# Scale and shift by the modulation rows moved from GpSimd to VectorE in the mix of an adaptive-layernorm block

## The chip, the cores and the metric

One core of a Trainium2 chip runs the whole block in one launch. The metric is the device time of that launch in microseconds. Five engines share the core's on-chip memory (SBUF): TensorE (PE in the profile) multiplies and transposes into PSUM, VectorE (DVE) and GpSimd (POOL) do elementwise work and statistics, ScalarE (ACT) does activations and evictions from PSUM, and SyncE (SP) issues the DMA transfers. Each engine runs its own instructions in the order of the program and waits on semaphores for the others.

## The reference

The input x is 4096 tokens by 256 features. A modulation row is made from a condition vector: mod = silu(c) @ wmod, cut into six rows of 256 (sa, ca, ga, sb, cb, gb). Then

```
h = layernorm(x) * (1 + ca) + sa
x = x + ga * attention(h)                # 16 heads, rope, causal
h = layernorm(x) * (1 + cb) + sb         # the change is here
x_attn = (layernorm(h) * ln_scale + ln_bias) @ attn_w.T + attn_b + h
out = gelu(experts(x_attn) @ next_w.T + next_b)     # 8 experts by position
x = x + gb * out
```

In the kernel mod_bc holds the six rows, copied to all 128 partitions; columns 4D to 5D hold 1 + cb, columns 3D to 4D hold sb.

## The kernel before

The program has four stages, each a block of its own that begins when the engines are through with the one before: the projection (queries, keys, values), the attention (most of the time, ordered by a planner), the mix, and the experts. The change lies in the mix, function mix_block.

The mix takes the 4096 tokens in 8 chunks of 512 (4 tiles of 128 tokens). For one chunk the steps are: attention output oc is turned by TensorE (L1138, 8 transposes) and taken to oT by ScalarE (L1205); TensorE multiplies it by wo_g (L1156, 16 matmuls); VectorE adds the input and writes x1 (L1271, two instructions, one for each PSUM bank) and takes the mean and variance (L1257, L1263; k = 0); POOL makes the inverse deviation and the shift (inverse_std, L1305 to L1315); ScalarE normalises to xn (L1197, four instructions); POOL multiplies xn by 1 + cb and adds sb, which gives h2 (L1330, L1334, each on 128 partitions by 1024). Then h2 is normalised a second time: VectorE's statistics of h2 (k = 1), POOL's inverse_std, ScalarE's xn. In parallel TensorE turns h2 (L1138) for the residual h2T. The second xn is turned, scaled to x3T (L1212), and multiplied by w_a (L1182), and VectorE adds bias and residual (L1287), which writes the token columns for the experts.

These steps are spread over 10 slots. In slot off, TensorE does in order: the wo product of chunk off; the turn of the second xn of chunk off-2; the turn of oc of chunk off+1; the turn of h2 of chunk off-1; the w_a product of chunk off-2. VectorE does: residual add and first statistics of chunk off; second statistics of chunk off-1; the w_a sum of chunk off-2. ScalarE does: x3T of off-2, oT of off+1, h2T of off-1, first xn of off, second xn of off-1. POOL does: first inverse_std of off, second of off-1, then h2 of chunk off. Slots 2 to 7 contain all of this (slot 7 lacks the turn of oc, as there is no chunk 8); slots 0, 1, 8 and 9 fill and empty the line. h2 and xn have two buffers each, by the parity of the chunk. After the last slot POOL makes the low part of the first expert's weights.

Semaphores that the change touches: xn_done[0] counts the tiles of the first xn, xn_done[1] of the second; scaled counts chunks whose scale is done (ScalarE waits for it before it overwrites an xn buffer); h2_done counts chunks of h2, and TensorE's turn and VectorE's second statistics wait for it; h2_ps counts turns of h2.

Of the kernel before, what the change touches and what calls it, by code (L numbers as in the profile page):

```python
# [25 lines left out]
P = 128  # L26
S = 4096
D = 256
# [6 lines left out]
TILES = CW // P  # L35
HALF = D // P
# [27 lines left out]
FREE = 1  # L64
# [241 lines left out]
def begin(engine, *semaphores):  # L306

    for s in semaphores:
        engine.sem_inc(s, FREE)


def alone(engine, passed):

    engine.sem_inc(passed, 1)
# [728 lines left out]
def mix_block(nc, sem, bank, ctx, a, x1, xaT, e):  # L1043
# [4 lines left out]
    def sb(name, shape, dt=F32):  # L1048
        return ctx.enter_context(nc.sbuf_tensor(name, shape, dt))
# [15 lines left out]
    xn = sb("xn2", [P, 2, 2, TILES, D])  # L1065
    h2 = sb("h2", [P, 2, TILES, D])
# [7 lines left out]
    st_done, mv_done, var_done, rstd_done, xn_done = (  # L1074
        [sem(f"m_{name}{k}") for k in range(2)] for name in ("st_done", "mv_done", "var_done", "rstd_done", "xn_done"))
    mean_done, shift_done = ([sem(f"m_{name}{k}") for k in range(2)] for name in ("mean_done", "shift_done"))
    scaled, h2_done = sem("m_scaled"), sem("h2_done")
    h2_ps, x3_ps, h2T_ev, x3T_ev, at_ps, xa_done = (sem("h2_ps"), sem("x3_ps"), sem("h2T_ev"), sem("x3T_ev"),
                                                    sem("at_ps"), sem("xa_done"))
# [3 lines left out]
    def there(i, off):  # L1083
        return not isinstance(i, int) or 0 <= off < CHUNKS

    def slots(engine, slot):

        for s in range(2):
            slot(0, s)
        with engine.Fori(0, 2) as i:  # L1090
            for off in (2, 3):
                slot(i, off)
        for s in range(6, SLOTS):
            slot(0, s)

    with nc.Block() as block:
# [151 lines left out]
        @block.vector  # L1248
        def _(dve):
            begin(dve, x1_done, xa_done)  # L1250
            dve.wait_ge(w_in, 48)

            def moments(k, i, off, src):

                par = off % 2
                for t in range(TILES):
                    nc.vector.bn_stats(stats[:, k, par, t, :], src(t)).then_inc(st_done[k], 1)  # L1257
                for t in range(TILES):
                    dve.wait_ge(st_done[k], TILES * (i * 2 + off) + t + 1)
                    if t == 0 and off >= 2:  # L1260
                        dve.wait_ge(shift_done[k], i * 2 + off - 1)
                    alone(dve, passed_dve)
                    nc.vector.bn_aggr(mv[:, k, par, t, :], stats[:, k, par, t, :]).then_inc(mv_done[k], 1)  # L1263

            def slot(i, off):
                par, last = off % 2, (off - 1) % 2
                if there(i, off):
                    dve.wait_ge(x_in[par], 16 * (i + off // 2 + 1))
                    for b in range(2):
                        dve.wait_ge(wo_ps, 2 * (i * 2 + off) + b + 1)  # L1270
                        nc.vector.tensor_tensor(  # L1271
                            x1[:, bass.ds((i * 2 + off) * TILES + 2 * b, 2), :],
                            bank(WO_BANKS[b]).rearrange("p (t d) -> p t d", t=2),
                            xs[:, par, 2 * b:2 * b + 2, :], ALU.add).then_inc(x1_done, 1)
                    dve.wait_ge(x1_done, FREE + 2 * (i * 2 + off) + 2)
                    alone(dve, passed_dve)
                    tile = lambda t: x1[:, bass.ds((i * 2 + off) * TILES + t, 1), :].rearrange("p o d -> p (o d)")
                    moments(0, i, off, tile)
                if there(i, off - 1):
                    dve.wait_ge(h2_done, i * 2 + off)  # L1280
                    moments(1, i, off - 1, lambda t: h2[:, last, t, :])
                if there(i, off - 2):

                    dve.wait_ge(h2T_ev, HALF * (i * 2 + off - 1))
                    for m in range(HALF):
                        dve.wait_ge(at_ps, FREE + HALF * (i * 2 + off - 2) + m + 1)
                        nc.vector.scalar_tensor_tensor(  # L1287
                            out=xaT[:, bass.ds(i * 2 + off - 2, 1), m, :].rearrange("p o s -> p (o s)"), in0=bank(O_BANKS[m]),
                            scalar=ab_col[:, m:m + 1], in1=h2T[:, par, m, :], op0=ALU.add, op1=ALU.add)\
                            .then_inc(xa_done, 1)  # L1290

            slots(dve, slot)

        @block.gpsimd
        def _(pool):
            nc.gpsimd.memset(half_neg[:, :], -0.5).then_inc(half_set, 1)
            pool.wait_ge(half_set, 1)

            def inverse_std(k, i, off):
                par = off % 2  # L1300
                pool.wait_ge(mv_done[k], TILES * (i * 2 + off + 1))
                if off >= 2 or (k == 1 and off >= 1):
                    pool.wait_ge(xn_done[k], (FREE if k else 0) + TILES * (i * 2 + off - 1))
                alone(pool, passed_pool)
                nc.gpsimd.tensor_scalar(var_e[:, k, par, :], mv[:, k, par, :, 1], EPS, None, ALU.add)\  # L1305
                    .then_inc(var_done[k], 1)
                nc.gpsimd.tensor_scalar(mean_n[:, k, par, :], mv[:, k, par, :, 0], -1.0, None, ALU.mult)\
                    .then_inc(mean_done[k], 1)
                pool.wait_ge(var_done[k], i * 2 + off + 1)
                nc.gpsimd.tensor_tensor(rstd[:, k, par, :], var_e[:, k, par, :], half_neg[:, :], ALU.pow)\  # L1310
                    .then_inc(rstd_done[k], 1)
                pool.wait_ge(mean_done[k], i * 2 + off + 1)
                pool.wait_ge(rstd_done[k], i * 2 + off + 1)
                alone(pool, passed_pool)
                nc.gpsimd.tensor_tensor(shift[:, k, par, :], mean_n[:, k, par, :], rstd[:, k, par, :], ALU.mult)\  # L1315
                    .then_inc(shift_done[k], 1)

            def slot(i, off):
                par = off % 2
                if there(i, off):  # L1320
                    inverse_std(0, i, off)
                if there(i, off - 1):
                    inverse_std(1, i, off - 1)
                if there(i, off):

                    pool.wait_ge(xn_done[0], TILES * (i * 2 + off + 1))
                    if off >= 2:
                        pool.wait_ge(h2_ps, HALF * (i * 2 + off - 1))
                        pool.wait_ge(xn_done[1], FREE + TILES * (i * 2 + off - 1))
                    nc.gpsimd.tensor_tensor(  # L1330
                        h2[:, par, :, :], xn[:, 0, par, :, :],
                        a["mod_bc"][:, 4 * D:5 * D].unsqueeze(1).broadcast_to([P, TILES, D]), ALU.mult).then_inc(scaled, 1)
                    pool.wait_ge(scaled, i * 2 + off + 1)
                    nc.gpsimd.tensor_tensor(  # L1334
                        h2[:, par, :, :], h2[:, par, :, :],
                        a["mod_bc"][:, 3 * D:4 * D].unsqueeze(1).broadcast_to([P, TILES, D]), ALU.add).then_inc(h2_done, 1)

            slots(pool, slot)

            for h in range(HALF):  # L1340
                pool.wait_ge(e["w1_hi"], h + 1)
                nc.gpsimd.tensor_tensor(e["w1_p"][1][:, h, :], e["w1_s"][:, h, :], e["w1_p"][0][:, h, :].bitcast(F32),
                                        ALU.subtract).then_inc(e["w1_lo"], 1)
            for n, ks in enumerate(K_HALVES):
                pool.wait_ge(e["w2_hi"], n + 1)
                nc.gpsimd.tensor_tensor(e["w2_p"][1][:, ks, :], e["w2_s"][:, ks, :], e["w2_p"][0][:, ks, :].bitcast(F32),
                                        ALU.subtract).then_inc(e["w2_lo"], 1)
# [334 lines left out]
```

## Time and profile before

| | us |
|---|---|
| median of 3 runs (1954.59 to 1958.3) | 1956.01 |
| profiled execution | 1959.48 |
| its span, first to last instruction | 1957.5 |
| the mix within it, from 1640.60 to 1742.10 | 101.5 |
| TensorE busy, whole span | 1847.3 |
| VectorE busy, whole span | 1657.9 |
| ScalarE busy, whole span | 1376.6 |
| POOL busy, whole span | 243.4 |

The profile is one execution. An engine that is busy has an instruction running; matmuls overlap each other, so TensorE's busy time isn't its peak rate. The trace gives each instruction its start and its duration, and, in brackets, how long the engine was idle before it and which instruction of which engine released it. Times below are counted from the start of the span. The granted clock is the part of TensorE's full clock that it was given in a stretch.

### The profile page before, as it was taken

To read this page: it belongs to the slowest core of one execution; us is meant where nothing else is said; L and a number is where in the kernel's file an instruction comes from. 1 tells how busy PE (TensorE), PEld (TensorE's weight loads), DVE (VectorE), ACT (ScalarE), POOL (GpSimd) and SP (SyncE) were. 2 spreads that over 40 slices of the span, in tenths; PEclk is the share of its full clock that TensorE was granted. 3 is DMA by queue.
4 is the path that set the end of the run, shared out by engine and by line. 5 is a ranking of instruction groups with operands and counts; after the bars stand their busy time and mean duration, and the time that the engine had idled before them with its cause. 6 is when DMAs were issued, how large, how long until landed. Compare 5 with 4: busy or idle time off the path is not lost. (4 is left out here: it accounts for less than half of the span.)

```text
span 1957.5 us, 37056 instructions
## 1 busy us (share of the span) xinstructions
PE 1847.3 (94%) x13224; PEld 965.8 (49%) x13224; DVE 1657.9 (85%) x2905; ACT 1376.6 (70%) x2739; POOL 243.4 (12%) x219
## 2 busy tenths in 40 slices
PE   7847999999999999999999999999999997989998
PEld 4525443443545444453544445444444424658886
DVE  5977999999999999989999998899999701648886
ACT  3422666668687788878787887877788895765553
POOL 4730000000000000000000000000000002754442
PEclk9975899999999999999999999999999998989999
DMA  5862000000103000000300000010000004213330
GB/s 170 240 176 85 27 19 19 19 19 1 38 11 91 10 10 10 9 11 2 91 10 10 9 10 7 7 34 10 2 2 2 2 1 146 76 52 98 107 107 33
DMA packets 58715, 87.10 MB, mean 44 GB/s; under 512 B 9428, under 2 KB 31444, under 8 KB 58552
## 3 DMA queue, kind: packets, MB, share of 16 engines
q1 hardware_dynamic: 58552, 84.89, 14.9%
q8 instruction: 106, 1.74, 0.4%
q14 instruction: 57, 0.47, 0.1%
HBM read 58.19 MB, written 20.97 MB: 40 GB/s over the span
## 5 line engine op out<-in xcount | busy, mean ns | idle before, releaser
L968 DVE TENSOR_REDUCE mx<-banks 128x1 f32<-128x512 f32 (+3 forms) x2304 | 1317.2, 637 | 77.5 <-PE banks L876 36.6
L938 ACT ACTIVATE prob<-banks 128x512 f32<-128x512 f32 (+3 forms) x2304 | 1116.7, 611 | 297.8 <-PE banks L860 198.0
L876 PE MATMUL banks<-k_aug,q_aug 48*128 48x512 f32 (+3 forms) x2304 | 698.8, 442 | 34.1 <-POOL later_h L1006 28.7
L860 PE MATMUL banks<-q_aug,k_aug 52*128 52x512 f32 (+3 forms) x2304 | 703.4, 444 | 21.5 <-ACT prob L938 10.0
L860 PEld LDWEIGHTS banks<-q_aug,k_aug 52*128 52x128 f32 x2304 | 326.3, 189 | 534.7 <-ACT prob L938 413.8
L913 PE MATMUL banks<-prob,v_all 128*17 128x512 f32 (+3 forms) x4608 | 574.3, 572 | 0.0
L876 PEld LDWEIGHTS banks<-k_aug,q_aug 48*128 48x128 f32 x2304 | 332.1, 191 | 102.9 <-ACT prob L938 40.4
L1015 POOL CAST nm_p<-nm 128x16 fp32r<-128x16 f32 x32 | 6.8, 211 | 1388.8 <-DVE nm L974 1388.8
L913 PEld LDWEIGHTS banks<-prob,v_all 128*17 128x17 f32 x4608 | 77.6, 95 | 171.7 <-issue 122.4
L867 PEld LDWEIGHTS banks<-later_h,id_h 64*128 64x128 f32 x1024 | 123.4, 191 | 5.6
L884 PEld LDWEIGHTS banks<-id_h,later_h 64*128 64x128 f32 x1024 | 123.2, 196 | 4.5
L867 PE MATMUL banks<-later_h,id_h 64*128 64x128 f32 x1024 | 124.1, 257 | 0.0
L884 PE MATMUL banks<-id_h,later_h 64*128 64x128 f32 x1024 | 123.2, 260 | 0.0
L1560 DVE TENSOR_TENSOR hid_lo<-hid,hid_hi 128x512 fp32r<-128x512 f32 x64 | 56.7, 911 | 22.7 <-ACT hid_hi L1498 21.8
L982 DVE RECIPROCAL l_inv<-banks 128x16 f32<-128x16 f32 x32 | 7.9, 245 | 76.7 <-PE banks L901 76.7
L693 PE MATMUL banks<-hT,w_qk 128*128 128x512 f32 x128 | 59.0, 616 | 1.9 <-ACT hT L619 1.9
L471 POOL TENSOR_TENSOR rest<-qk,cs 128x1024 f32<-128x1024 f32 x16 | 53.6, 3369 | 32.1 <-ACT qk L629 32.1
L1498 ACT ACTIVATE w_hi<-w_s 128x1024 fp32r<-128x1024 f32 x28 | 28.0, 1051 | 41.9 <-PE banks L1389 41.9
L1389 PE MATMUL banks<-xe_hi,w_hi 128*128 128x512 f32 x128 | 51.1, 399 | 3.2 <-DVE xe_lo L1551 3.2
L945 ACT ACTIVATE small_rows<-banks 8x512 f32<-8x512 f32 x32 | 18.4, 575 | 50.3 <-PE banks L893 50.3
L1389 PE MATMUL banks<-xe_lo,w_hi 128*128 128x512 f32 x128 | 51.4, 401 | 0.0
L1523 ACT ACTIVATE hid<-banks,b_s 128x512 f32<-128x512 f32 x64 | 43.8, 687 | 10.3 <-PE banks L1389 8.5
(117 smaller groups left out, 1444.2 us busy)
## 6 DMA issues: line engine op xcount, KB each, us to landing
parts_scratch<-p SPq DMA_DIRECT2D x64, 256.0 KB, 4.2
w_s<-in_w SPq DMA_DIRECT2D x16, 1024.0 KB, 5.7
xs<-in_x SPq DMA_DIRECT2D x16, 512.0 KB, 4.7
q_aug<-parts_scratch SPq DMA_DIRECT2D x64, 128.0 KB, 2.5
k_aug<-parts_scratch SPq DMA_DIRECT2D x64, 128.0 KB
cs<-in_rope SPq DMA_DIRECT2D x8, 512.0 KB, 5.9
q_aug<-parts_scratch SPq DMA_DIRECT2D x64, 64.0 KB, 2.5
k_aug<-parts_scratch SPq DMA_DIRECT2D x64, 64.0 KB
```

Source lines behind the costliest of these rows:

```text
L471: nc.gpsimd.tensor_tensor(rest[:, par, eo, :, :], qk[:, eo, :, :], cs[:, par, 1:2, :].broadcast_to([P, 2, CW]), ALU.mult)\
L693: mm = nc.tensor.matmul(bank(QK_BANKS + 2 * eo + b), w_qk[:, h, eo, b, :], hT[:, off % 2, h, :], start=(h == 0), stop=(h == HALF - 1))
L860: mm = nc.tensor.matmul(bank(to)[:, q0:CW], keys, q_aug[rows, n % QRING, b, q0:CW], start=True, stop=True)
L867: mm = nc.tensor.matmul(bank(to)[:, q0:q0 + P], id_h[tile, half, :], later_h[tile, half, :], start=False, stop=True, skip_group_check=True)
L876: mm = nc.tensor.matmul(bank(to)[:, 0:width], q_aug[rows, n % QRING, b, t * P:(t + 1) * P], k_aug[rows, b, key_slot(n, kc)[0], 0:width], s ...
L884: mm = nc.tensor.matmul(bank(to)[:, t * P:width], later_h[tile, half, :], id_h[tile, half, :], start=False, stop=True, skip_group_check=True)
L913: mm = nc.tensor.matmul(pv[32 * j:32 * j + VW, q0:CW], v_all[:, g, kb, j, :], prob[:, s % PROBS, j, q0:CW], start=(kb == 0), stop=(s == LA ...
L938: nc.scalar.activation(prob[:, s % PROBS, j, q0:CW], bank(from_bank)[:, q0:CW], ACT.Exp, scale=float(HD) ** -0.5).then_inc(act_read, 1)
L968: nc.vector.tensor_reduce(mx[:, n % QRING, r, b, t, kc:kc + 1], bank(from_bank)[:, 0:unit_width(i)], AX_X, ALU.max).then_inc(dve_read, 1)
L1389: mm = nc.tensor.matmul(out, lhs(p), rhs(q), start=start and n == 0, stop=stop and n == len(PASSES) - 1)
L1523: nc.scalar.activation(hid[:, k % HB, :], bank(k % HB), ACT.Gelu, bias=b1_s[:, off % 2, k:k + 1]).then_inc(h_act, 1)
L1560: nc.vector.tensor_tensor(hid_p[1][:, k, :], hid[:, k % HB, :], hid_p[0][:, k, :].bitcast(F32), ALU.subtract).then_inc(h_lo, 1)
```

## The change

The two POOL instructions that make h2 of chunk off, in POOL's slot off, are taken out. VectorE gets the same two instructions, for chunk off-1 in slot off, between the first statistics of chunk off and the second statistics of chunk off-1 (last is the parity of chunk off-1). The waits move with them, with counts for the earlier chunk; the wait for h2_ps falls away.

```diff
@@ VectorE, slot(i, off), behind moments(0, i, off, tile)
                 if there(i, off - 1):
+                    dve.wait_ge(xn_done[0], TILES * (i * 2 + off))
+                    if off >= 2:
+                        dve.wait_ge(xn_done[1], FREE + TILES * (i * 2 + off - 2))
+                    nc.vector.tensor_tensor(
+                        h2[:, last, :, :], xn[:, 0, last, :, :],
+                        a["mod_bc"][:, 4 * D:5 * D].unsqueeze(1).broadcast_to([P, TILES, D]), ALU.mult).then_inc(scaled, 1)
+                    dve.wait_ge(scaled, i * 2 + off)
+                    nc.vector.tensor_tensor(
+                        h2[:, last, :, :], h2[:, last, :, :],
+                        a["mod_bc"][:, 3 * D:4 * D].unsqueeze(1).broadcast_to([P, TILES, D]), ALU.add).then_inc(h2_done, 1)
                     dve.wait_ge(h2_done, i * 2 + off)
                     moments(1, i, off - 1, lambda t: h2[:, last, t, :])
@@ POOL, slot(i, off), behind the two inverse_std
-                if there(i, off):
-                    pool.wait_ge(xn_done[0], TILES * (i * 2 + off + 1))
-                    if off >= 2:
-                        pool.wait_ge(h2_ps, HALF * (i * 2 + off - 1))
-                        pool.wait_ge(xn_done[1], FREE + TILES * (i * 2 + off - 1))
-                    nc.gpsimd.tensor_tensor(
-                        h2[:, par, :, :], xn[:, 0, par, :, :],
-                        a["mod_bc"][:, 4 * D:5 * D].unsqueeze(1).broadcast_to([P, TILES, D]), ALU.mult).then_inc(scaled, 1)
-                    pool.wait_ge(scaled, i * 2 + off + 1)
-                    nc.gpsimd.tensor_tensor(
-                        h2[:, par, :, :], h2[:, par, :, :],
-                        a["mod_bc"][:, 3 * D:4 * D].unsqueeze(1).broadcast_to([P, TILES, D]), ALU.add).then_inc(h2_done, 1)
```

## Rows read from the trace of the kernel before

**Rows 1.** Windows: length, busy us of each engine, granted clock, DMA share, GB/s.
```profile
1640.60:1742.10 101.50, 84.85 (x376) 60.29 (x376) 50.26 (x161) 63.01 (x114) 73.48 (x84) 0.91 0.26 91
1692.24:1702.41 10.17, 9.77 (x50) 7.15 (x49) 6.24 (x20) 7.53 (x16) 8.08 (x11) 1.00 0.16 53
1743.60:1747.00 3.40, 2.82 (x7) 2.27 (x8) 0.43 (x1) 0.00 (x0) 0.00 (x0) 0.51 0.88 123
```

**Rows 2.** Waits within 1640 to 1742: total us, times, longest.
```profile
DVE x L1271 <- PE banks L1156: 27.6, 16, 10.3
...
PE banks L1138 <- POOL h L1334: 10.0, 7, 5.4
```

**Rows 3.** Timeline of slot 5: start, us, instruction, [idle before <-releaser].
```profile
1692.24 3.62 PE L1156 MATMUL banks<-wo_g,oT 128*128 128x256 f32 x16
...
1695.59 2.36 POOL L1334 TENSOR_TENSOR h<-h,mod_bc 128x1024 f32<-128x1024 f32 x1
1696.03 0.69 DVE L1271 TENSOR_TENSOR x<-banks,xs 128x512 f32 x1 [1.03 <-PE banks L1156]
1696.57 1.04 PE L1138 MATMUL banks<-id_f,oc 128*128 128x128 f32 x8
...
1698.01 1.09 PE L1138 MATMUL banks<-id_f,h 128*128 128x128 f32 x8 [0.40 <-POOL h L1334]
1698.18 0.41 DVE L1263 BATCH_NORM_AGGREGATE mv<-stats 128x2 f32<-128x6 f32 x4
1698.51 1.37 DVE L1257 BATCH_NORM_STATS2 stats<-h 128x6 f32<-128x256 f32 x4
...
1698.82 0.23 POOL L1305 TENSOR_SCALAR var_e<-mv 128x4 f32<-128x4 f32 x1 [0.87 <-DVE mv L1263]
...
1698.93 3.64 PE L1182 MATMUL banks<-x3T,w_a 128*128 128x512 f32 x8
...
1702.41 3.62 PE L1156 MATMUL banks<-wo_g,oT 128*128 128x256 f32 x16
```

**Rows 4.** Timeline: VectorE's pairs in the projection, and the first expert's start.
```profile
69.43 2.77 DVE L536 TENSOR_TENSOR p<-rot,p 128x1024 fp32r<-128x1024 f32 x2
...
69.95 1.20 POOL L458 TENSOR_SCALAR var_e<-mv 128x4 f32<-128x4 f32 x1
...
72.12 2.35 DVE L526 TENSOR_TENSOR rot<-rot,rest 128x1024 f32<-128x1024 f32 x2
...
1742.08 0.69 DVE L1549 CAST xe_hi<-att_o 128x1024 fp32r<-128x1024 f32 x1 [0.32 <-PEq L1096]
...
1742.81 1.23 DVE L1551 TENSOR_TENSOR xe_lo<-att_o,xe_hi 128x1024 fp32r<-128x1024 f32 x1
...
1744.18 0.76 PE L1389 MATMUL banks<-xe_hi,w_hi 128*128 128x512 f32 x1 [3.21 <-DVE xe_lo L1551]
```

**Rows 5.** Timeline of slots 1 and 2.
```profile
1651.06 2.08 ACT L1197 ACTIVATE xn<-x,shift,rstd 128x256 f32<-128x256 f32 x4 [3.11 <-POOL shift L1315]
...
1653.91 0.41 DVE L1263 BATCH_NORM_AGGREGATE mv<-stats 128x2 f32<-128x6 f32 x4
...
1658.02 1.97 PE L1138 MATMUL banks<-id_f,h 128*128 128x128 f32 x8 [5.43 <-POOL h L1334]
...
1664.53 0.69 DVE L1271 TENSOR_TENSOR x<-banks,xs 128x512 f32 x1 [1.02 <-PE banks L1156]
...
1667.59 1.09 PE L1138 MATMUL banks<-id_f,h 128*128 128x128 f32 x8 [0.94 <-POOL h L1334]
```

**Rows 6.** Timeline of slots 7 and 8.
```profile
1712.63 3.62 PE L1156 MATMUL banks<-wo_g,oT 128*128 128x256 f32 x16
...
1717.87 1.09 PE L1138 MATMUL banks<-id_f,h 128*128 128x128 f32 x8 [0.75 <-POOL h L1334]
...
1725.19 1.09 PE L1138 MATMUL banks<-id_f,xn 128*128 128x128 f32 x8 [2.79 <-ACT xn L1197]
...
1729.82 5.40 PE L1182 MATMUL banks<-x3T,w_a 128*128 128x512 f32 x8
```

## The prediction

> **What bounds the kernel now.** I read the views in this order: windows of the mix, the waits in it, then the timeline of one slot. The mix fills 101.5 us, from the first wo product at 1640.60 to the last VectorE instruction before the experts. In a steady slot TensorE is busy for 9.77 of 10.17 us, VectorE for only 6.24 and POOL for 8.08 [rows 1]. So TensorE bounds the middle of the mix, and every engine's share of the whole span says nothing about it. TensorE's waits on the POOL line that writes h2 come to 10.0 us in 7 places, but VectorE's waits on the wo product to 27.6 us in 16 [rows 2]: VectorE looks idle because it is always behind the current chunk's product, and that is where the pair is now put.
>
> The timeline of slot 5 [rows 3] gives the order that matters. T is the start of the wo product (1692.24). The second residual add on VectorE starts at T+3.79. TensorE finishes turning oc at T+5.37 (1697.61) and turns h2 at T+5.77, 0.40 after it was free, released by POOL's add. The product with w_a follows, and the next wo product starts 4.40 after the h2 turn. POOL made h2 while TensorE did the wo product and two turns.
>
> **The change, part by part.** Removed from POOL: two 128x1024 instructions per chunk, 2.36 each [rows 3]. They occupied POOL beside TensorE; only their last 0.40 a slot was on the path. Added to VectorE: the same two per chunk, behind the first statistics. No DMA is issued or moved and SP's queue is untouched.
>
> Price on VectorE: two 128x1024 additions from SBUF take 2.35 back to back, one 1.21 [rows 4]. The shift depends on the scale, so 1.21 + 0.04 (the gap between such dependent instructions, xe_hi's end to xe_lo; an estimate) + 1.21 = 2.46. Beside POOL's small instructions the same kind of pair took 2.77 instead of 2.35: 0.42 more, while POOL's 128x4 instruction took 1.20 [rows 4]. In the changed mix, POOL starts its inverse deviation just when VectorE's scale begins, which is the same situation. I take 2.46 + 0.42 = 2.88; the bounds are 2.46 and 5.5, the latter if the add stands behind a whole rstd (1.04) and both stretch further, toward what POOL's large ones do.
>
> Place on VectorE: in order, behind the second residual add and the statistics. From the second residual add to the first instruction behind the aggregation is 2.48 (1696.03 to 1698.51). TensorE starts 0.14 after the VectorE instruction that released it (1742.81 + 1.23 to 1744.18) [rows 3, 4]. So h2's turn starts 2.48 + 2.88 + 0.14 = 5.50 after the second residual add; now it is 1.98 (1696.03 to 1698.01). The loop h2 turn, w_a product, wo product, residual add, statistics, scale, shift, h2 turn closes through TensorE and VectorE: 3.79 + 5.50 + 4.40 = 13.69 for a slot, where it is 10.17: **+3.52**. TensorE's idle time before the h2 turn grows from 0.40 to 3.92.
>
> What could lengthen it further is covered. ScalarE's xn of chunk j follows h2T of chunk j-1, which ends about 1.8 after the h2 turn starts; POOL, even with 1 us more on two of its instructions, has the factor by then, and xn is done before the next scale needs it. The second statistics and the w_a sum of VectorE lie behind the pair, beside the w_a and the next wo product. If this cover went, xn would add its own 2.08.
>
> Now the slots:
> - Slot 1: the aggregation starts at 1653.91, xn of chunk 0 is ready before (1651.06 + 2.08), so the scale starts 0.33 later (as 1698.18 to 1698.51 in rows 3), at 1654.24, and h2 is turned at 1654.24 + 2.88 + 0.14 = 1657.26, against 1658.02 now [rows 5]: -0.8. The early slots gain, as POOL's pair was exposed there.
> - Slot 2: TensorE's clock is still low, so I carry 0.4 of it. The second residual add starts at 1664.1, the h2 turn at 1669.6 against 1667.59 [rows 5]: the lag is **+2.0**.
> - Slots 3 to 6: 4 x 3.52 = **+14.1**.
> - Slots 7 to 9: the h2 turn of slot 7 comes at T+9.29, against 5.24 (1712.63 to 1717.87) [rows 6]: +4.0. The last h2 then needs no POOL pair of some 4.8 (2 x 2.36 and the gap) behind xn but VectorE's of 2.46, which gives 2.3 back: **+1.7** net (bounds -1 and +4.0, the last if the turn of xn is what waits).
> Together +17.8.
>
> **TensorE's clock.** Before the product of 1744.18, TensorE idled 3.21, and the stretch around it shows a granted clock of 0.51, the 1.2 GHz level, where the slot of rows 3 shows 1.00, the 2.4 GHz level [rows 1, 4]. In the changed kernel each of the six h2 turns of slots 2 to 7 follows 3.9 us of idle time, longer than that. In the stretch at 0.51 TensorE was busy for 2.82 us at half speed, so it lost 1.4 [rows 1]. In another the w_a product lasts 5.40, against 3.64, and an h2 turn 1.97, against 1.09 [rows 3, 5, 6]: 1.76 + 0.88 = 2.6 lost. A fall costs one of these. Not every stretch need fall. I take four falls at 1.4: **+5.6**, bounds 0 and 6 x 2.6 = 15.6.
>
> Sum: 2.0 + 14.1 + 1.7 + 5.6 = +23.4. The profiled execution took 1959.48, so 1982.9 there. The median of the runs is 1956.01, 3.5 lower, so 1979.4.
>
> The row on VectorE's pair beside POOL leaves open who holds whom. The Trainium skill (SBUF — State Buffer, section "SBUF: two separate sides") says that the port pair which a two-input VectorE instruction shares with GpSimd is locked for a whole instruction, not divided. The trace's 1.20 instead of 0.23 for POOL's 128x4 instruction agrees. By that rule the add could stand behind a whole rstd; the sum would then be 6 x (1.04 - 0.42) = 3.7 more. I keep the row's 0.42.
>
> **Rivals.**
> 1. The clock stays up. A wait of 2.79 before the turn at 1725.19 left that turn at 1.09, full speed [rows 6]; against it stands the wait of 3.21. +17.8: 1973.8. Chance 0.22.
> 2. The clock falls in every slot with the long price, or POOL and VectorE block each other more: 17.8 + 15.6 = 33: 1989. For it, the 1.97 and 5.40 rows; against it, that the w_a and wo products run on for 7 us without a pause. Chance 0.15.
> 3. Faster: the wait on POOL's h2 is what counts, the pair halves, and TensorE gets h2 when it is free. All 10.0 us [rows 2] would go: 1946. It decides at one point: the pair would have to start before T+5.37 - 3.02 = T+2.35, and VectorE is in order behind a residual add that starts at T+3.79. Only if the pair ran well ahead of that (it is written behind it) could this be. Chance 0.03. The Trainium skill (GPSIMD Engine Reference, section "Engine selection") sends elementwise work on a tile to VectorE, GpSimd being about twice slower with two inputs; the rows' 2.36 and 1.21 agree on the price, and by price alone the change would gain. The place in the order is what I expect to decide.
> 4. Nothing seen: VectorE's 3.9 idle us of a slot (10.17 - 6.24) swallow the pair. They would, were TensorE not waiting for this very result. Chance 0.03: about 1956.
>
> **Numbers.** Forecast (1979.4) 0.57, the rest as above. The range has to take in the clock's bounds and the port's: 1968 (rival 1 with the tail at -1 and nothing from POOL) to 1989. What this kernel's measurement can tell from no change is about 0.2%, 4 us. Slower 0.94, within 0.03, faster 0.03.
>
> **What would show it.** In the timeline after, slots of 13.7 us or more; TensorE idle 3.5 to 4 us before each h2 turn, released by VectorE's add; VectorE's pair at 1.21 and up to 1.6; POOL's first var_e of a slot stretched to about 1.2; a granted clock below 1.00 in the middle of the mix; attention and experts unchanged. Wrong: a slot near 10.2, the h2 turn waiting for something else (xn through POOL), or a mix that is longer with the clock at 1.00 throughout.

## The result and the profile after

The changed kernel took 1984.92, 1985.77 and 1989.31 us, the kernel before 1954.59 to 1959.23, median 1957.15. The ratio is 1.0145 (95% interval 1.013 to 1.0161), so about 28 us slower; forecast were 1979.4 us and a range of 1968 to 1989. The profiled execution took 1984.92 with a span of 1983.0. A fourth execution took 3193.1 us; it counts as a slow run and is left out of the ratio and of the 1985.8 below, the median of the other three.

The windows of the changed kernel, with the columns of [rows 1]: the mix from the first wo product to the first product of the experts, then slots 4 and 5. The same stretch of the kernel before runs from 1640.60 to 1744.18:

```profile
1640.60:1744.18 103.58, 84.85 (x376) 60.32 (x377) 52.16 (x162) 63.01 (x114) 73.48 (x84) 0.91 0.26 89
```

```profile
1639.10:1772.14 133.04, 98.23 (x376) 68.64 (x377) 71.74 (x178) 63.20 (x114) 47.81 (x68) 0.83 0.20 69
...
1690.45:1705.30 14.85, 11.30 (x50) 8.24 (x49) 8.76 (x22) 6.94 (x13) 5.02 (x8) 0.89 0.21 71
1705.30:1721.20 15.90, 12.44 (x50) 8.66 (x49) 8.73 (x22) 8.12 (x16) 5.05 (x8) 0.79 0.11 34
```

The mix is 29.5 us longer; what stands ahead of it is 1.5 shorter and the experts behind it 2.5 shorter in this execution, which gives the 25.5 between the two spans. TensorE has 13.4 us more busy time in the mix for the same 376 matmuls: that is the lower clock, 0.83 against 0.91. A slot that was 10.17 at a clock of 1.00 [rows 1] is 14.85 or 15.90 at 0.89 or 0.79.

The waits of the changed kernel within the mix (total, times, longest):

```profile
DVE att_o L1298 <- PE banks L1182: 36.2, 16, 6.4
DVE x L1271 <- PE banks L1156: 29.3, 16, 10.3
...
PE banks L1138 <- DVE h L1288: 28.1, 8, 4.2
```

TensorE's wait for h2 was 10.0 us in 7 places, on POOL [rows 2]; now it is 28.1 in 8, on VectorE. VectorE itself still waits 29.3 for the wo product: it has room, only not at the point where TensorE wants the result.

Slot 4 in the timeline of the changed kernel shows the steps of [rows 3]; T is 1690.45:

```profile
1690.45 3.62 PE L1156 MATMUL banks<-wo_g,oT 128*128 128x256 f32 x16
...
1694.23 0.69 DVE L1271 TENSOR_TENSOR x<-banks,xs 128x512 f32 x1 [1.03 <-PE banks L1156]
...
1694.78 1.04 PE L1138 MATMUL banks<-id_f,oc 128*128 128x128 f32 x8
...
1696.38 0.41 DVE L1263 BATCH_NORM_AGGREGATE mv<-stats 128x2 f32<-128x6 f32 x4
1696.75 1.23 DVE L1284 TENSOR_TENSOR h<-xn,mod_bc 128x1024 f32<-128x1024 f32 x1
1697.08 0.98 POOL L1316 TENSOR_SCALAR var_e<-mv 128x4 f32<-128x4 f32 x1 [9.85 <-DVE mv L1263]
1698.01 1.22 DVE L1288 TENSOR_TENSOR h<-h,mod_bc 128x1024 f32<-128x1024 f32 x1
1698.15 1.17 POOL L1318 TENSOR_SCALAR mean_n<-mv 128x4 f32<-128x4 f32 x1
...
1699.37 1.96 PE L1138 MATMUL banks<-id_f,h 128*128 128x128 f32 x8 [3.55 <-DVE h L1288]
...
1701.13 4.33 PE L1182 MATMUL banks<-x3T,w_a 128*128 128x512 f32 x8
```

The second residual add starts at T+3.78, the scale 2.52 later, both instructions last 2.48 together, and TensorE turns h2 at T+8.92 instead of T+5.77. It idled 3.55 us before, and the turn then takes 1.96 instead of 1.09 and the w_a product 4.33 instead of 3.64. POOL's var_e and mean_n take 0.98 and 1.17 instead of 0.23; each ends just behind a VectorE instruction of the pair. VectorE's sixteen instructions of this kind take 1.19 to 1.23, so the pair isn't delayed at all.

### The profile page after: what moved, and what is told of

It is laid out like the page before. It is cut to its first block and busy times, and to the rows that moved or that the text cites. A ratio compares the mean times of both kernels' runs of the same rounds, so it can differ in the third digit from the quotient of the medians.

```text
span 1983.0 us, 37055 instructions
## 1 busy us (share of the span) xinstructions
PE 1856.4 (94%) x13224; PEld 971.5 (49%) x13224; DVE 1677.5 (85%) x2921; ACT 1376.8 (69%) x2739; POOL 217.7 (11%) x203
## 5 line engine op out<-in xcount | busy, mean ns | idle before, releaser
L1387 PE MATMUL banks<-hid_lo,w_hi 128*128 128x512 f32 x128 | 51.0, 398 | 0.0
```

The lines of the kernel that those rows point to most:

```text
L1387: mm = nc.tensor.matmul(out, lhs(p), rhs(q), start=start and n == 0, stop=stop and n == len(PASSES) - 1)
```

## The experiments

Two theories. **Place**: the pair costs because it stands behind the residual add and the statistics of the next chunk, in the loop that TensorE closes; and TensorE's idle time takes its clock down, which costs by itself. **Room**: VectorE pays for 20 us of added work, and the clock only follows. The table sums up what follows; a slot is the mean of slots 3 to 6, from wo product to wo product, read in each timeline.

| kernel | pair | slot, us | granted clock there | time, us (median) |
|---|---|---|---|---|
| before | POOL, early | 10.17 | 1.00 | 1957.2 to 1957.8 |
| changed | VectorE, late | 15.35 | 0.79 to 0.89 | 1985.8 |
| e1_warm | VectorE, late, TensorE kept busy | 13.16 | 1.00 | 1967.3 |
| e2_first | VectorE, early | 10.17 | 1.00 | 1955.9 |
| e3_between | VectorE, middle | 10.42 | 1.00 | 1957.4 |
| e4_shift | half of it late | 13.14 | 0.90 | 1970.5 |
| e8_shift_warm | as e4, TensorE kept busy | 11.85 | 1.00 | 1963.7 |
| e5_late_pool | POOL, late | 20.35 | 0.75 | 2015.3 |

**e1_warm**, the clock taken out:

```diff
                 if there(i, off - 1):
-                    pe.wait_ge(h2_done, i * 2 + off)
                     if off >= 2:
                         pe.wait_ge(h2T_ev, HALF * (i * 2 + off - 1))
+                    if off < CHUNKS:
+                        for n in range(FILL):                # FILL = 28
+                            nc.tensor.transpose(bank(H_BANKS[0])[:, (n % TILES) * P:(n % TILES + 1) * P],
+                                                a["id_f"][:, :], a["id_f"][:, :])
+                    pe.wait_ge(h2_done, i * 2 + off)
```

The wait for h2T_ev, which frees the bank, now stands ahead of the transposes, and the wait for h2 behind them.

> The changed kernel, with 28 spare transposes of the identity on TensorE ahead of each h2 turn of slots 1 to 7, into the PSUM bank that the turn then overwrites; no result depends on them. They fill most of the 3.5 us in which TensorE waits for VectorE's add. Theory (the place of the pair costs about 3.1 us a slot, the clock's falls another 1.4 to 2.7): granted clock 1.00 through slots 3 to 7, slots of 13.3 us instead of 14.7 to 15.9, the mix 12 to 13 us shorter than in the changed kernel, about 1973. Rival (the clock only follows and what lengthens the slots is VectorE's own work): slots stay at 15 or more, 1985 or above.

It took 1967.3 us, ratio to the kernel before 1.0043 (1.0027 to 1.006). Windows of its mix and of its slots 3 to 6, columns as above, then its slot 4 on TensorE (T is 1686.05):

```profile
1640.81:1757.46 116.65, 103.69 (x572) 80.16 (x573) 71.74 (x178) 63.03 (x114) 47.83 (x68) 0.96 0.23 79
1672.87:1725.50 52.63, 51.15 (x306) 40.69 (x305) 34.94 (x88) 29.80 (x56) 20.17 (x32) 1.00 0.16 50
```

```profile
1686.05 3.62 PE L1157 MATMUL banks<-wo_g,oT 128*128 128x256 f32 x16
...
1691.25 3.22 PE L1174 MATMUL banks<-id_f 128*128 128x128 f32 x28
1694.89 1.09 PE L1139 MATMUL banks<-id_f,h 128*128 128x128 f32 x8 [0.42 <-DVE h L1293]
1695.82 3.60 PE L1187 MATMUL banks<-x3T,w_a 128*128 128x512 f32 x8
1699.26 3.62 PE L1157 MATMUL banks<-wo_g,oT 128*128 128x256 f32 x16
```

The h2 turn still comes at T+8.84, released by VectorE, so the place is as before it; but it takes 1.09 and the w_a product 3.60. The mix is 116.65, 16.4 shorter than in the changed kernel (12 to 13 were expected), and still 13.1 longer than before. The matmuls that no one needs make the kernel 18 us faster. This separates the two parts of the loss: 16.4 of the 29.5 went with the clock, and 13.1 stayed. The medians of whole kernels divide it a little differently, 18.5 and 9.5. Two things within the 13.1 are not the place. Slot 0, in which the pair isn't made yet, is 0.7 longer in this execution (its wo product took 6.41 instead of 5.72). And in slot 2 the spare transposes were themselves in the way:

```profile
1665.51 3.22 PE L1174 MATMUL banks<-id_f 128*128 128x128 f32 x28
...
1666.14 1.22 DVE L1293 TENSOR_TENSOR h<-h,mod_bc 128x1024 f32<-128x1024 f32 x1
...
1668.56 1.04 PE L1139 MATMUL banks<-id_f,h 128*128 128x128 f32 x8
```

VectorE's add was through at 1667.36, and the turn came 1.20 later, not 0.14. So the place is worth 11.3 to 12.4 us.

**e2_first**, the same two instructions at the head of VectorE's slot:

```diff
+                if there(i, off - 1):
+                    make_h2(i, off)          # the two waits, scale, wait, shift, as in the changed kernel
                 if there(i, off):
                     dve.wait_ge(x_in[par], 16 * (i + off // 2 + 1))
...
                     moments(0, i, off, tile)
                 if there(i, off - 1):
-                    ...                      # the same instructions and waits, where the changed kernel has them
                     dve.wait_ge(h2_done, i * 2 + off)
```

> The changed kernel, with VectorE's pair for chunk off-1 moved to the head of its slot, ahead of the residual adds of chunk off. Same instructions on the same engines. Theory (the place in VectorE's order costs the time, not the pair): h2 is ready at T+3.2, before TensorE has done its turns, so the wait goes; a new loop pair, residual adds, statistics, POOL's inverse deviation, xn of 10.3 us sets the slot; slots of 10.2 to 10.5, about 1953 to 1958. Rival (VectorE has no room for 2.5 us more a slot): 1970 or above.

It took 1955.9 us, ratio 0.9992 (0.9981 to 1.0002): no difference from the kernel before, and 30 us off the changed kernel, without one instruction less on VectorE. Slot 4 on VectorE, then on TensorE (T is 1683.13):

```profile
1683.45 0.75 DVE L1303 SCALAR_TENSOR_TENSOR att_o<-banks,ab_col,h2T 128x512 f32 x1 [0.97 <-PE banks L1182]
1684.12 1.22 DVE L1270 TENSOR_TENSOR h<-xn,mod_bc 128x1024 f32<-128x1024 f32 x1
1685.37 1.23 DVE L1274 TENSOR_TENSOR h<-h,mod_bc 128x1024 f32<-128x1024 f32 x1
1686.52 1.28 DVE L1286 TENSOR_TENSOR x<-banks,xs 128x512 f32 x2
...
1688.33 1.04 PE L1138 MATMUL banks<-id_f,h 128*128 128x128 f32 x8
1689.70 3.70 PE L1182 MATMUL banks<-x3T,w_a 128*128 128x512 f32 x8 [0.33 <-ACT oT L1205]
```

h2 is there at T+3.5 and its turn waits for nothing. The pair fills the time in which VectorE used to wait for the wo product, and the statistics start at T+4.81, where they started at T+4.62. The slot is none the less 10.17 as before: the 0.40 that TensorE waited for h2 is now a wait of 0.33 to 0.48, one step later, for ScalarE's oT ahead of the w_a product. So a quicker h2 was worth nothing here. VectorE has room for the pair:

```profile
1672.97:1713.63 40.66, 39.07 (x194) 28.64 (x192) 33.63 (x88) 29.56 (x56) 13.25 (x32) 1.00 0.21 65
```

It is busy for 33.63 of the 40.66 us of slots 3 to 6, where it was busy for 24.95 of 40.68 in the kernel before.

**e3_between** puts make_h2 between the two residual adds (`if b and there(i, off - 1): make_h2(i, off)` in the loop over the banks).

> The changed kernel, with the pair between the two residual adds, where VectorE idles 1.0 us for the second bank of the wo product. Theory (place): h2 ready at T+5.3, when TensorE is free for it; the second residual add 1.5 later than before, and with it xn; the second xn may reach TensorE's turn up to 0.9 late. Slots of 9.9 to 10.9, 1953 to 1962. Rival (room on VectorE): 1970 or above.

1957.4 us, ratio 0.9995 (0.9986 to 1.0005). In slots 3 to 6 h2's turn does not wait here either, but the second xn reaches TensorE up to 0.34 late, and slots are 10.42. Of three places in VectorE's order, the two ahead of the second residual add cost nothing that can be measured; the late one costs 28 us.

**e4_shift**, half of the change: POOL keeps the scale in its old place, VectorE makes only the shift, where the changed kernel has it.

> Half the change: the scale stays on POOL in its old place, the shift alone is made by VectorE where the changed kernel makes it. Theory (place): h2 turned at T+7.6, TensorE idle 2.2 us ahead of it, slots of 12.0; if such a wait leaves the clock up, 1962 to 1966; if it falls as in the changed kernel, 1968 to 1976. Rival (the cost is in proportion to VectorE's work): half of the 29 us that the whole change costs, 1971, at a granted clock of 1.00.

1970.5 us, ratio 1.0057 (1.004 to 1.0074). On TensorE, one slot:

```profile
1674.09 3.62 PE L1156 MATMUL banks<-wo_g,oT 128*128 128x256 f32 x16
...
1681.60 1.09 PE L1138 MATMUL banks<-id_f,h 128*128 128x128 f32 x8 [2.15 <-DVE h L1282]
1682.53 5.30 PE L1182 MATMUL banks<-x3T,w_a 128*128 128x512 f32 x8
1687.66 3.62 PE L1156 MATMUL banks<-wo_g,oT 128*128 128x256 f32 x16
```

The turn comes at T+7.51, as the place theory has it (7.6). But behind some 2.2 us of idle time the clock was already down in four of the five slots that had such a stretch (2 to 5, not 6): the turn itself still takes 1.09, and the w_a product 5.30. The windows of slots 3 to 6 and of slot 6 alone:

```profile
1674.09:1726.63 52.54, 43.99 (x193) 30.23 (x192) 29.85 (x84) 28.93 (x54) 24.16 (x37) 0.90 0.15 50
1714.88:1726.63 11.75, 9.73 (x49) 7.11 (x48) 7.46 (x21) 5.97 (x11) 4.99 (x10) 1.00 0.00 0
```

The clock branch of the expectation that said 1968 to 1976 holds. By the median alone this run could not be told from the other theory, whose figure for the time, half of the loss or 1971, it meets too. The granted clock of 0.90, where that theory had 1.00, and the next run separate them.

**e8_shift_warm** adds 17 such transposes a slot to e4_shift.

> e4_shift (scale on POOL in its old place, shift alone on VectorE behind the first statistics), with 17 spare transposes of the identity on TensorE ahead of the h2 turn of slots 1 to 7, on which no result depends. In e4_shift the h2 turn comes at T+7.5 and four w_a products last 5.3 us instead of 3.6. Theory (the place costs by where h2's turn comes, the clock by itself): slots of 11.9 at a granted clock of 1.00, 7 to 9 us below e4_shift, about 1962. Rival (the long w_a products wait for data, not for the clock): no change, 1969.

1963.7 us, ratio 1.0031 (1.002 to 1.0041), 6.8 below e4_shift where 7 to 9 were expected. Slot 4 (T is 1685.93) and the window of slots 3 to 6:

```profile
1685.93 3.62 PE L1157 MATMUL banks<-wo_g,oT 128*128 128x256 f32 x16
...
1693.44 1.09 PE L1139 MATMUL banks<-id_f,h 128*128 128x128 f32 x8 [0.29 <-DVE h L1287]
1694.37 3.60 PE L1187 MATMUL banks<-x3T,w_a 128*128 128x512 f32 x8
```

```profile
1674.05:1721.44 47.39, 46.34 (x262) 35.89 (x261) 29.84 (x84) 30.20 (x56) 25.70 (x37) 1.00 0.16 56
```

Its w_a products in slots 2 to 7 take 3.60, its h2 turns in slots 3 to 6 come at T+7.4 to T+7.5, its slots are 11.85. So at full clock the slot follows the turn of h2: at T+5.77 it is 10.17, at T+7.51 11.85, at T+8.84 13.16.

**e5_late_pool**, the fourth corner: POOL makes the pair, but for chunk off-1 behind its first inverse deviation of slot off.

> The pair stays on POOL, but is made where the changed kernel has it: for chunk off-1 in slot off, between POOL's first and second inverse deviation, so behind the first statistics of chunk off. With the kernel before (POOL, early), the changed kernel (VectorE, late) and e2_first (VectorE, early) this is the fourth corner. Theory (place decides, the engine sets only the price of the pair): h2 turned at about T+13.3 (residual add 3.79, statistics 2.5, inverse deviation 2.2, pair 4.8), slots of 17.7 at full clock and up to 20.4 with a fall in each, 2003 to 2020. Rival (VectorE is what costs): near the kernel before, 1957 to 1965.

2015.3 us, ratio 1.0291 (1.0273 to 1.0309), by far the slowest, with nothing moved to VectorE. Its window of slots 3 to 6 and one wait:

```profile
1682.91:1764.29 81.38, 49.55 (x194) 34.51 (x193) 25.41 (x80) 30.84 (x57) 31.96 (x40) 0.75 0.10 33
```

```profile
PE banks L1138 <- POOL h L1333: 58.6, 8, 8.6
```

VectorE is busy for 25.41 of 81.38 us there, and h2 is turned at T+13.3, as expected. With the room theory this kernel should have been the fast one. The engine makes the price of the pair: late on POOL +58, late on VectorE +28; early it makes none.

**e6_between_fill and e7_before_fill** ask whether the clock's falls outside the steady slots, at both ends of the mix, are worth removing, in e3_between and in the kernel before. Each gets spare transposes in front of waits that already idle TensorE (the numbers stand here in place of the program's constants):

```diff
+            fill(H_BANKS[0], 20)         # ahead of the first turn of oc
+                    if off == 1:
+                        fill(H_BANKS[0], 22)        # e7_before_fill: 36
+                    if off == CHUNKS:
+                        fill(X3_BANKS[0], 28)       # e7_before_fill: 22, and 12 ahead of the h2 turn
+            for k in range(14):          # ahead of the first expert, into a bank not yet used
```

> e3_between, with spare transposes of the identity on TensorE, on which no result depends, in the four places where it idles longest outside the steady slots: 20 ahead of the first turn of oc, 22 ahead of the h2 turn of slot 1, 28 ahead of the second xn's turn in slot 8, 14 ahead of the first expert. If idle time ahead of a product costs by the clock it takes down: the stretches at the low level there (1636 to 1646, 1657 to 1660, 1728 to 1732, 1746 to 1749 in e3_between) go in part, 4 to 8 us, 1949 to 1953. Rival (those stretches lose nothing on the path): 1956 to 1958.

> The kernel before, with the same spare transposes: 20 ahead of the first turn of oc, 36 ahead of the h2 turn of slot 1, 22 and 12 ahead of the two turns of slot 8, 14 ahead of the first expert. Same theories: 1949 to 1953, or 1956 to 1958.

1954.7 us, ratio 0.9986 (0.9974 to 0.9997), and 1955.9 us, ratio 0.9991 (0.998 to 1.0003). The size was missed: 4 to 8 us were expected, 3.0 and 1.8 came, the second within its uncertainty. The windows of the two mixes:

```profile
1641.00:1741.93 100.93, 87.60 (x440) 64.03 (x441) 70.34 (x178) 62.90 (x114) 35.79 (x68) 0.98 0.25 89
```

```profile
1639.89:1743.26 103.37, 89.46 (x461) 66.56 (x461) 52.16 (x162) 62.96 (x114) 73.54 (x84) 0.98 0.27 91
```

The clock rose to 0.98 in both, but the mix of e7_before_fill is as long as that of the kernel before, 103.58. One reason is that in the first slots and the last TensorE waits for a chain through other engines, and being quicker there it waits longer: 1.20 instead of 0.31 for the second xn of slot 2, 1.62 instead of none for the last one. The other is slot 1, where the transfer of oc took up the time that the spare transposes were meant to fill:

```profile
1652.04 1.09 PE L1139 MATMUL banks<-id_f,oc 128*128 128x128 f32 x8 [3.04 <-DMA oc<-att_o]
1652.92 2.35 POOL L1346 TENSOR_TENSOR h<-h,mod_bc 128x1024 f32<-128x1024 f32 x1
1652.97 5.76 PE L1145 MATMUL banks<-id_f 128*128 128x128 f32 x36
1658.57 1.04 PE L1139 MATMUL banks<-id_f,h 128*128 128x128 f32 x8
```

POOL's add was through at 1655.27, and the 36 transposes kept h2 waiting until 1658.57, over 3 us. So this run doesn't show what the clock at the two ends is worth in the kernel before; with fewer transposes it could be more. e6_between_fill is the one version whose interval lies wholly below 1; its ratio is 0.14% below.

## Why the prediction was right, and where it was not

The sign and the range held, and so did the mechanism: the pair stands behind VectorE's work on the next chunk, TensorE waits for it, and the clock falls. Sizes in its sum did not hold, and they cancelled each other in part. Point by point:

- **What bounds the mix, and the place.** Right. TensorE waits for VectorE's add in each of 8 turns of h2, and e2_first and e5_late_pool show that it is the place.
- **Price of the pair.** The step "2.46 + 0.42 = 2.88" failed in its second term. The pair lasts 2.48. The 0.42 was read in the projection as VectorE's delay by POOL's small instructions. The trace of before points to another source when the pair is split:

```profile
66.64 3.33 POOL L471 TENSOR_TENSOR rest<-qk,cs 128x1024 f32<-128x1024 f32 x1
...
69.43 1.63 DVE L536 TENSOR_TENSOR p<-rot,p 128x1024 fp32r<-128x1024 f32 x1
```

  The first of the two began 0.54 before POOL's large instruction ended (69.97) and took 1.63; the second was of ordinary length. In the mix no large POOL instruction runs by then. VectorE starts first there, and POOL's 128x4 instructions end just behind it. The Trainium skill says (SBUF — State Buffer, section "SBUF: two separate sides") that of a VectorE instruction with two inputs in SBUF and a GpSimd instruction that reads SBUF, whichever starts first gets the shared port pair for its whole instruction; the 0.98 to 1.17 of POOL's instructions beside an unchanged 1.22 of VectorE's agree. The 3.7 that the prediction worked out for an add behind a rstd did not come, as the rstd never started first: in slot 4 it began at 1699.29, when the shift had ended at 1699.23.
- **A slot.** Forecast 13.69 at full clock, 13.16 in e1_warm: less by the 0.42, and by 0.1 from the h2 turn to the next wo product. Slots 3 to 6 were put at +14.1 and are 4 x (13.16 - 10.17) = +12.0 there.
- **Slots 1 and 2**: put at +2.0, nothing in e1_warm (23.98 against 23.95 from the wo product of slot 1 to that of slot 3; that kernel has lost the clock's falls there and has 1.1 of its own transposes in it). **Slots 7 to 9**: put at +1.7, +0.4 (31.96 against 31.55 to the first expert). The place in all: 17.8 forecast, 12.4 at most measured.
- **The clock.** "Four falls at 1.4", +5.6, is the term that was most mis-sized: 16.4. The price of a fall was bounded well, the number of falls wasn't. All six turns of h2 of slots 2 to 7 took 1.96 or 1.97, so the clock was down behind every stretch of 3.3 to 4.2 us. Against the slots of e1_warm the four of the middle lost 2.7, 1.6, 2.7 and 1.7: near the two ends of the prediction's 1.4 to 2.6, in turn. That makes 8.8 in the middle, 3.4 in slots 1 and 2, where the h2 turns again ran slow, and 4.3 in the last three. The prediction had no row for four falls in six; the row of 2.79 us that left a turn at full speed [rows 6] was one row, and e4_shift fell behind 2.15.
- So the forecast of +23.4 came near the mix's +29.5 with the place 5.4 too large, the clock 10.8 too small, and 0.7 in slot 0 that it didn't have. That the sum was near is partly luck. The range, which took in six falls at the full price, is what covered it.
- **Attention and experts unchanged.** Not quite: they were 1.5 and 2.5 shorter in the profiled execution, which hides 4 us of the mix's loss. The first expert shows a part of it. Its products started at a granted clock of 1.00, where the kernel before had 0.51 [rows 1]. This goes either way from run to run (0.50 in e8_shift_warm, 1.00 in e4_shift), so it isn't put down to the change.
- **Rival 1** (clock up, +17.8) is the place alone; e1_warm is nearly that kernel (0.96 over its mix), at 13.1. **Rival 2** is nearest in time (1989), and its first half, a fall in every slot, is what happened; its price was the mean of both, 2.2, not 2.6 in each. Its second half, more blocking between POOL and VectorE, did not.
- **Rival 3** (faster) named the point that decides: the pair's start at T+2.35. In e2_first it starts at about T+1 and the wait is gone, but instead of the 10.0 us nothing measurable was won, because oT is next in line, 0.4 behind. **Rival 4** (nothing seen) was right that VectorE has the room, as e2_first shows, and wrong in that the room doesn't help where TensorE waits for this very result.
- The rule of the Trainium skill to prefer VectorE for elementwise work (GPSIMD Engine Reference, section "Engine selection") agrees with the prices in the traces, 2.36 to 1.22, and late on VectorE is 30 us better than late on POOL. The sign against the kernel before came from the place, as forecast.

What stays open: what makes the clock fall. The length of the wait ahead doesn't decide it. In the changed kernel TensorE idled 3.21 us ahead of the first expert, exactly as in the kernel before [rows 4], and here the clock was up; a wait of 2.37 in slot 8 left its turn at 1.09 too:

```profile
1755.20 1.09 PE L1138 MATMUL banks<-id_f,h 128*128 128x128 f32 x8 [2.37 <-DVE h L1288]
...
1771.90:1775.40 3.50, 3.26 (x14) 2.69 (x15) 0.09 (x1) 1.53 (x2) 0.00 (x0) 1.00 0.47 106
```

(The second line is a window, with the columns of [rows 1].) Against them stand the falls behind 2.15 to 2.22 us in e4_shift, and slot 6 of the same kernel, which had 2.02 and stayed up. So something beside the length of that wait counts; no run here shows what.

## What to carry to other kernels

Before moving work to an engine with idle time, look at which side of that engine's waits the work will stand: VectorE had 3.9 idle us in each slot, nearly all of them in waits of 0.8 to 1.0 for a bank of TensorE ahead of its w_a sums and residual adds, and the pair was put behind the last residual add. Ahead of the wait it costs nothing, behind it every us goes onto the loop. Then ask how long TensorE will idle in one piece, and price the slower clock for most such pieces, not for a few: here it cost more than the wait itself. Useless transposes bought it back, though only where TensorE was what the rest waited for, and only if they end before the awaited result is there.

## What the runs showed of the hardware

- In e4_shift the granted clock fell from the 2.4 to the 1.2 GHz level behind idle stretches of TensorE of 2.15 to 2.22 us, in slots 2 to 5 (0.90 over slots 3 to 6), and stayed up behind one of 2.02. A stretch of 3.21 us ahead of the first expert left it up in the changed kernel and down in the kernel before.
- A POOL instruction on 128x4 that met a running two-input VectorE instruction from SBUF took 0.98 to 1.17 instead of 0.23, and ended about 0.1 us behind it. VectorE's kept its 1.22.
- Twenty-eight transposes that feed nothing, in each of seven slots, held the granted clock at 1.00 over slots 3 to 6 and took 18 us off the changed kernel.
